# Softmax weights as fp16 pairs, turned by DMA and not by TensorE, in an attention block on Trainium2

**Trace summary.** The page is one execution under the profiler, slowest core; times in us unless marked ns, Lnnn a source line. Parts: engine busy times, 40 slices in busy tenths (PEclk is TensorE's granted clock), DMA queues, the critical chain, the costliest instruction groups (busy, mean ns, idle before and its releaser), DMA issues.

```text
span 1261.3 us, 21390 instructions
## 1 busy us (share of the span) xinstructions
PE 1214.9 (96%) x6220; PEld 1001.3 (79%) x6220; DVE 834.5 (66%) x1932; ACT 589.3 (47%) x1129; POOL 467.6 (37%) x511
## 2 busy tenths in 40 slices
PE   7999999999999999999999999999999998999998
PEld 3878878878788788787887887878878875777776
DVE  6566657764666577646565776465657769888886
ACT  3355545543555455435554554355545553323212
POOL 2443433234434332344343323443433213444421
PEclk9999999999999999999999999999999999999999
DMA  8110001011100010111000101110000051232132
GB/s 279 44 58 26 17 18 51 1 36 37 58 27 17 18 51 1 36 36 59 27 17 18 51 1 36 36 58 27 17 1 1 1 144 39 65 71 66 50 95 78
DMA packets 93391, 55.71 MB, mean 44 GB/s; under 512 B 29820, under 2 KB 82556, under 8 KB 93276
## 3 DMA queue, kind: packets, MB, share of 16 engines
q1 hardware_dynamic: 90588, 49.45, 13.7%
q10 hardware_dynamic: 2688, 4.84, 1.1%
HBM read 52.17 MB, written 2.10 MB: 43 GB/s over the span
## 4 chain that ended last, share of the span: by engine, by line
PE 79%; DVE 12%; issue 4%; ACT 2%; DMA 1%; POOL 1%; DVEq 0%; ACTq 0%; POOLq 0%
PE ps L1067 17%; PE ps L1069 16%; PE ps L1068 16%; PE ps L1178 9%; PE ps L1189 5%; PE ps L1191 5%; PE ps L1190 5%; DVE znib L976 2%; PE ps L1275 1%; PE ps L1276 1%; PE ps L1277 1%; DVE znib L972 1%; DVE dif L978 1%; DVE act L1018 1%; PE ps L1077 1%
## 5 line engine op out<-in xcount | busy, mean ns | idle before, releaser
L507 POOL TENSOR_SCALAR probs<-probs,inv 128x128 f32<-128x128 f32 (+7 forms) x256 | 195.4, 767 | 525.3 <-DVE inv L886 524.5
L642 ACT ACTIVATE probs<-probs,shift,consts 128x128 f32<-128x128 f32 (+7 forms) x256 | 222.1, 868 | 85.2 <-DVE shift L881 80.2
L926 DVE TENSOR_TENSOR pt_lo<-ps,pt_hi 128x512 fp32r<-128x512 f32 x288 | 196.4, 684 | 33.0 <-ACT pt_hi L668 31.8
L668 ACT ACTIVATE pt_hi<-ps 128x512 fp32r<-128x512 f32 x288 | 169.3, 591 | 54.5 <-PE ps L1178 53.8
L874 DVE CUSTOM_DVE_ANT_0 probs<-ps,sdist 128x128 f32<-128x128 f32 (+7 forms) x256 | 191.9, 750 | 2.0 <-PE ps L1069 1.2
L1178 PE MATMUL ps<-ident,probs 128*128 128x128 f32 x1152 | 174.9, 274 | 7.8 <-DVE pt_lo L926 7.2
L1178 PEld LDWEIGHTS ps<-ident,probs 128*128 128x128 f32 x1152 | 142.2, 140 | 47.4 <-DVE pt_lo L926 9.9
L1067 PE MATMUL ps<-k_hi,q_hi 128*128 128x512 f32 (+4 forms) x384 | 148.9, 388 | 2.8 <-DVE low L874 2.8
L1069 PE MATMUL ps<-k_hi,q_lo 128*128 128x512 f32 (+4 forms) x384 | 131.4, 342 | 0.0
L1068 PE MATMUL ps<-k_lo,q_hi 128*128 128x512 f32 (+4 forms) x384 | 131.2, 342 | 0.0
L1069 PE MATMUL ps<-h_hi,w_lo 128*128 128x512 f32 x320 | 126.2, 395 | 4.0 <-issue 4.0
(11 more groups left out here) (131 smaller groups left out, 2274.7 us busy)
## 6 DMA issues: line engine op xcount, KB each, us to landing
w_raw<-w_qkv_dram SPq DMA_DIRECT2D x80, 256.0 KB, 2.9
wo_raw<-w_o_dram SPq DMA_DIRECT2D x8, 1024.0 KB, 5.3
wmod<-w_mod_dram ACTq DMA_DIRECT2D x4, 1024.0 KB, 9.4
q<-gate_q_dram SPq DMA_DIRECT2D x40, 64.0 KB, 2.3
q<-up_q_dram SPq DMA_DIRECT2D x40, 64.0 KB, 3.5
qd<-down_q_dram SPq DMA_DIRECT2D x10, 256.0 KB, 3.2
x<-x_dram SPq DMA_DIRECT2D x8, 256.0 KB, 3.8
wmod<-w_mod_dram SPq DMA_DIRECT2D x2, 1024.0 KB, 6.5
```

The source lines that it names most:

```text
L507: pool.tensor_scalar(rows, rows, inv[:, i % 2, g:g + 1], 1.0, ALU.mult, ALU.mult).then_inc(normed, 1)
L642: nc.scalar.activation(rows, rows, ACT.Exp, scale=consts[:, 2, hd, g:g + 1], bias=shift[:, i % 2, g:g + 1], accum_out=rowsum[:, i % 2, g:g ...
L668: nc.scalar.activation(pt_hi[:, b % PT, :], ps[:, T_BANK + b % 2, :], ACT.Copy).then_inc(pt_hi_done, 1)
L926: dve.tensor_tensor(pt_lo[:, b % PT, :], ps[:, T_BANK + b % 2, :], r32(pt_hi[:, b % PT, :]), ALU.subtract).then_inc(pt_split, 1)
```

**Timings so far.**

| what | before |
|---|---|
| time, median of 3 runs | 1265.92 us |
| span of the profiled execution, first to last instruction | 1261.3 us |
| TensorE busy (matmul) | 1214.9 us, 96% |
| TensorE weight loads, overlapping | 1001.3 us, 79% |
| VectorE busy | 834.5 us, 66% |
| ScalarE busy | 589.3 us, 47% |
| GpSimd busy | 467.6 us, 37% |
| granted TensorE clock, mean | 0.998 |
| chain that ended last | TensorE 79%, VectorE 12% |
| data moved by DMA | 55.71 MB, 44 GB/s mean |

**Reference program.**

```python
qkv = hidden_states @ w_qkv
q = qkv[..., :NH * D].reshape(B, S, NKV, G, D)          # NH 32, NKV 8, D 128, S 1024, G 4
k = qkv[..., NH * D:NH * D + NKV * D].reshape(B, S, NKV, D)
v = qkv[..., NH * D + NKV * D:].reshape(B, S, NKV, D)
scores = jnp.einsum('bqhgd,bkhd->bhgqk', q, k) * scale
...
bias = -slopes[:, :, None, None] * sqrt_dist
bias = jnp.where(rel[None, None] >= 0, bias, -jnp.inf)
attn = jax.nn.softmax(scores + bias[None], axis=-1)
out = jnp.einsum('bhgqk,bkhd->bqhgd', attn, v).reshape(B, S, NH * D)
return out @ w_o
```

**Modification.** The weights of a softmax row are multiplied by the reciprocal times 2^15 and written by GpSimd as an fp16 high part, and VectorE writes the fp16 low part from the same row. Two transposing DMAs per head, one for each part, issued from SyncE, put them into a double-buffered tile with keys on the partitions. v is kept as two fp16 parts too, scaled by a factor computed from a bound; the product with v is still three matmuls for each block, now of fp16 operands. TensorE's transposes, the copy by ScalarE and the subtraction by VectorE of each transposed block are gone. The rows live in three slots instead of a tile for all four heads. The loop over pairs is pipelined: the first projections and scores of a pair are issued in the last units of the pair before, and the last pair stands outside the loop. The weight ring has two slots instead of four, with a buffer of its own for v's weights.

```diff
@@ buffers
-    v_hi = place("v_hi", [P, 2, NT, D], F32R)
-    v_lo = place("v_lo", [P, 2, NT, D], F32R)
-    probs = place("probs", [P, 2, G, S], F32)
-    pt_hi = place("pt_hi", [P, PT, G * P], F32R)
-    pt_lo = place("pt_lo", [P, PT, G * P], F32R)
+    v16 = place("v16", [P, 2, 2, NT, D], F16)
+    rows = place("rows", [P, ROW_SLOTS, S], F32)
+    p16 = place("p16", [P, ROW_SLOTS, 2 * S], F16)
+    pt = [place("pt_even", [P, 2 * (NT - 1), G, P], F16), place("pt_odd", [P, 2 * NT, G, P], F16)]
...
@@ SyncE
+TURNS = [(0, 0), (1, 0), (0, 1), (1, 1), (2, 0), (3, 0), (2, 1), (3, 1)]
...
+            def turn(it, n, g, part):
+
+                h, i = n * G + g, n % NT
+                slot, w, ns = ROW_SLOT[h % HEADS], (n % NT + 1) * P, n % NT + 1
+                sp.wait_ge(p_lo_done if part else p_hi_done, it * HEADS + (h + 1))
+                alone(sp)
+                if g == 0 and part == 0:
+                    sp.wait_ge(pv_done, it * UNITS + (n + 1))
+                    alone(sp)
+                sp.dma_start_transpose(pt[i % 2][:, part * ns:(part + 1) * ns, g, :],
+                                       p16[:, slot, part * w:(part + 1) * w]).then_inc(rows_turned[slot], 16)
...
+                for g, part in TURNS:
+                    if there:
+                        turn(it, nxt, g, part)
+                    if (g, part) == (1, 1) and uses:
+                        load_use(it, uses[0])
...
@@ GpSimd
-                def normalise(hd, i, g):
-                    pool.wait_ge(inv_ready, it * (UNITS * G) + ((hd * NT + i) * G + g + 1))
-                    alone(pool)
-                    rows = probs[:, i % 2, g, 0:(i + 1) * P]
-                    pool.tensor_scalar(rows, rows, inv[:, i % 2, g:g + 1], 1.0, ALU.mult, ALU.mult
-                                       ).then_inc(normed, 1)
+            def weights_hi(it, n, g):
...
+                pool.tensor_scalar(inv_up[:, i % 2, g:g + 1], inv[:, i % 2, g:g + 1], P_SCALE, 1.0,
+                                   ALU.mult, ALU.mult).then_inc(inv_raised, 1)
+                pool.wait_ge(inv_raised, it * HEADS + (h + 1))
+                if slot_count(h):
+                    pool.wait_ge(rows_turned[slot], it * (32 * SLOT_TOTAL[slot]) + 32 * slot_count(h))
+                alone(pool)
+                pool.tensor_scalar(p16[:, slot, 0:w], rows[:, slot, 0:w], inv_up[:, i % 2, g:g + 1], 1.0,
+                                   ALU.mult, ALU.mult).then_inc(p_hi_done, 1)
...
@@ ScalarE
-                                nc.scalar.activation(pt_hi[:, b % PT, :], ps[:, T_BANK + b % 2, :], ACT.Copy
-                                                     ).then_inc(pt_hi_done, 1)
...
@@ VectorE
-                                dve.tensor_tensor(pt_lo[:, b % PT, :], ps[:, T_BANK + b % 2, :],
-                                                  r32(pt_hi[:, b % PT, :]), ALU.subtract).then_inc(pt_split, 1)
...
-                    dve.tensor_tensor(shift[:, i % 2, g:g + 1], low[:, i % 2, g:g + 1],
-                                      consts[:, 1, hd, g:g + 1], ALU.mult).then_inc(shift_ready, 1)
...
+            def weights_lo(it, n, g):
+                h, i = n * G + g, n % NT
+                slot, w = ROW_SLOT[h % HEADS], (i + 1) * P
+                dve.wait_ge(p_hi_done, it * HEADS + (h + 1))
+                dve.scalar_tensor_tensor(out=p16[:, slot, w:2 * w], in0=rows[:, slot, 0:w],
+                                         scalar=inv_up[:, i % 2, g:g + 1], in1=p16[:, slot, 0:w],
+                                         op0=ALU.mult, op1=ALU.subtract).then_inc(p_lo_done, 1)
...
@@ TensorE
-                def transpose_block(hd, i, s):
...
-                        ins = pe.transpose(ps[:, T_BANK + b % 2, g * P:(g + 1) * P],
-                                           probs[:, i % 2, g, s * P:(s + 1) * P], ident[:, :])
...
-                    o, v1, v2 = ps[:, O_BANK, :], v_hi[:, hd, s, :], v_lo[:, hd, s, :]
-                    p1, p2 = pt_hi[:, b % PT, :], pt_lo[:, b % PT, :]
...
+            def attend(it, n):
+                hd, i = n // NT, n % NT
+                ns, o = i + 1, ps[:, O_BANKS[n % 2], :]
+                for g in range(G):
+                    h = n * G + g
+                    pe.wait_ge(rows_turned[ROW_SLOT[h]], it * (32 * SLOT_TOTAL[ROW_SLOT[h]]) + 32 * (slot_count(h) + 1))
...
+                for s in range(ns):
+                    v1, v2 = v16[:, hd, 0, s, :], v16[:, hd, 1, s, :]
+                    p1, p2 = pt[i % 2][:, s, :, :], pt[i % 2][:, ns + s, :, :]
                     pe.matmul(o, v1, p1, start=(s == 0), stop=False)
                     pe.matmul(o, v1, p2, start=False, stop=False)
                     ins = pe.matmul(o, v2, p1, start=False, stop=(s == i))
...
+            def unit(it, n, final):
...
+                if i < NT - 1:
+                    score(it, n + 1, 0)
+                    score(it, n + 1, 1)
+                    if not (final and fill_q(hd, i)[1] == N):
+                        project(it, *fill_q(hd, i))
+                    score(it, n + 1, 2)
+                    score(it, n + 1, 3)
+                    if n > 0:
+                        output_product(it, n - 1)
+                    if fill_v(hd, i):
+                        project(it, *fill_v(hd, i))
+                    attend(it, n)
...
```

More of the change, by code:

```diff
@@ L54 @@
 UNITS = 2 * NT
-BLOCKS = NT * (NT + 1)
-A, B = 0, 1
+HEADS = UNITS * G
+P_SCALE = 2.0 ** 15
+V_TOP = 2.0 ** 15
+H_BOUND = 22.63
+TINY = 1e-30
+A, B, N = 0, 1, 2
 GATE_BANK = 0
@@ L64 @@
 MOD_BANK = 6
[L65 to L71, removed]
+FILL_BANK, Y_BANK = 5, 7
+O_BANKS = (4, 6)
 NORM_PARTS = [[slice(0, 4), slice(4, 8)], [slice(0, 8)]]
@@ L76 @@
 LNF = 4
[L77 to L98, removed]
@@ L121, in score_slots @@
[L121 to L146, removed]
@@ L149, in group_bank, with fill_q, fill_v @@
[L149 to L155, removed]
+def fill_q(hd, i):
+    return ("q", hd, i, 1) if i < G else ("q", hd + 1, i - G, 0)
+def fill_v(hd, i):
+    return ("v", A, i + 2, 0) if hd == A and i + 2 < NT else None
+GROUPS = [("v", A, 0, 0), ("v", A, 1, 0)]
+for _hd in (A, B):
+    for _i in range(NT):
+        GROUPS.append(fill_q(_hd, _i))
+        if fill_v(_hd, _i):
+            GROUPS.append(fill_v(_hd, _i))
+    GROUPS += [("k", _hd + 1, 0, 0), ("k", _hd + 1, 0, 1)]
@@ new lines @@
+NF = len(GROUPS)
+EARLY = 6
+EARLY_GROUPS = GROUPS[-EARLY:]
+EARLY_BANKS = (1, 2, 3, 5, 6, 5)
+USES = [g for g in GROUPS if g[0] == "q" or (g[0] == "k" and g[3] == 0)]
+NU = len(USES)
+EARLY_USES = 5
+RING = 2
+ROW_SLOT = [h % 3 for h in range(HEADS - 4)] + [0, 1, 2, 1]
+ROW_SLOTS = 3
+TURNS = [(0, 0), (1, 0), (0, 1), (1, 1), (2, 0), (3, 0), (2, 1), (3, 1)]
+SLOT_TOTAL = [ROW_SLOT.count(s) for s in range(ROW_SLOTS)]
+def group_index(kind, hd, n, half):
+    if (kind, hd, n, half) in GROUPS:
+        return GROUPS.index((kind, hd, n, half))
+    return GROUPS.index((kind, N, n, half)) - NF
@@ L158, in score_width, with last_user @@
+def last_user(h):
+    before = [b for b in range(h - HEADS, h) if ROW_SLOT[b % HEADS] == ROW_SLOT[h % HEADS]]
+    return before[-1]
 def score_width(i):
@@ L323, in build @@
     s_biased = sem("s_biased")
-    shift_ready = sem("shift_ready")
     exp_done = sem("exp_done")
     inv_ready = sem("inv_ready")
[L327 to L330, removed]
+    inv_raised = sem("inv_raised")
+    p_hi_done = sem("p_hi_done")
+    p_lo_done = sem("p_lo_done")
+    rows_turned = [sem(f"rows_turned{i}") for i in range(ROW_SLOTS)]
     pv_done = sem("pv_done")
@@ L421, in _ @@
-            sp.wait_ge(s_done, PAIRS * UNITS * G)
+            load_use(0, -5)
+            load_use(0, -4)
+            load_wv(0)
+            for r in range(-3, 1):
+                load_use(0, r)
+            load_wo(0, A)
+            load_use(0, 1)
+            for g, part in TURNS:
+                turn(0, 0, g, part)
+            def unit(it, n, final):
+                nxt = n + 1
+                there = nxt < UNITS or not final
+                uses = [r for r in loads_in(n) if not final or r < NU - EARLY_USES]
+                for g, part in TURNS:
+                    if there:
+                        turn(it, nxt, g, part)
+                    if (g, part) == (1, 1) and uses:
+                        load_use(it, uses[0])
+                    if (g, part) == (3, 1) and len(uses) > 1:
+                        load_use(it, uses[1])
+                if n == 1:
+                    load_wo(it, B)
+                if n == NT - 2 and not final:
+                    sp.wait_ge(proj_done, it * NF + (group_index("v", A, NT - 1, 0) + EARLY + 1))
+                    alone(sp)
+                    load_wv(it + 1)
+                if n == NT + 2 and not final:
+                    load_wo(it + 1, A)
@@ L422, in _ @@
+            with sp.Fori(0, PAIRS - 1) as it:
+                for n in range(UNITS):
+                    unit(it, n, False)
+            for n in range(UNITS):
+                unit(PAIRS - 1, n, True)
```

(253 more changed lines are left out.)

572 lines of the change are left out of this document (243 added, 329 removed).

**Effect.** The edit cost 5.7% of the run time.

The changed kernel takes 1339.59 us, median of four runs (1335.56 to 1342.29), beside 1266.1 us for the kernel before, measured again with it: a ratio of 1.0573, 95% interval 1.0544 to 1.0601. It is 73.5 us slower.

The account below looks back on a forecast made before the run. The prediction took TensorE to bound the attention. With its savings, VectorE close behind and some waits, a pair takes about 193 us, 62 less, four times: 1266 - 248 = 1018 us; predicted 1020 us, range 930 to 1190.

Parts of the forecast that it names:

- the serial chain: In attention: minimum, exponential, reciprocal, high part, low part, DMA, with three row slots for four heads; waits expected, no size given.
- The forecast pair: One pair of key heads in the changed kernel: 180 to 210 us expected, about 193 us, 62 less than before.
- TensorE bounds the kernel before: Attention before the change: matmuls busy 250 of 255 us a pair at full clock, VectorE 159, GpSimd 98.
- The transposes give back 44 us a pair: Transposes taken off TensorE: 174.9 us of busy time in all, 44 us a pair.
- The fp16 product gives 0 to 40 us a pair: 864 matmuls with v, about 400 ns each as fp32r: between no gain and 213 ns each, 0 to 40 us a pair.
- the 167 to 206 of the forecast: TensorE's time a pair, in us, left after the savings from transposes and fp16 products.
- VectorE stays near 155 us a pair, close behind TensorE, with some waits: VectorE in attention: loses 49 us a pair of old low parts, gains 54 us of new ones; waits expected.
- TensorE's clock: TensorE in attention: busy times taken at full clock, fp16 matmuls at best one column per cycle of the granted 2.4 GHz.
- The rival: Transposing DMAs run serially on their queue: 18.4 us a unit, 294 us a pair, 1422 us; chance of slower 0.16.
- the forecast's other case: DMA path: 128 transposing DMAs a pair, 19 MB in all, fit under 190 us if they overlap.

**Why the prediction was wrong.**

The main cause of the loss is VectorE's program order. The change put a step of GpSimd (high part) between two steps of VectorE (reciprocal and low part) of the same head, and VectorE's instructions come in an order in which it stands until GpSimd has finished: 57 us in a pair of key heads that lasts 270.7 us. The scores of the next unit wait behind that. Moving only the low parts of the third and fourth head (and the fourth's reciprocal) later in VectorE's order, in 14 of 16 units and with all work kept, took the kernel from 1339.6 to 1261.1 us, which is more than the whole loss of 73.5 us.

The step of the prediction that failed is twofold: it expected the waits of the serial chain to cost little beside TensorE, and it took TensorE's savings from the length of single matmuls. The forecast pair was 193 us, the measured one 270.7. Of these 78 us some 23 lie in the savings of TensorE (a pair could come down to about 216 us, see below), the other 55 in TensorE's waits and in the lower clock that came with them.

Point by point:

- *TensorE bounds the kernel before.* Right: it is busy for 248 of 252.5 us of a pair, at a granted clock of 1.00.
- *The transposes give back 44 us a pair.* The term was mis-sized. It took 174.9 us of busy time, four pairs, from rows with a mean of 274 ns for each transpose. That mean is the time from start to end of one; the next starts long before. The timeline of the kernel before shows what they occupy, four of them (merged in one row) between the start at 498.08 and the next matmul at 498.44:

```profile
497.38 0.40 PE L1189 MATMUL ps<-pt_hi,v_hi 128*128 128x512 f32 x1
497.62 0.40 PE L1190 MATMUL ps<-pt_lo,v_hi 128*128 128x512 f32 x1
497.85 0.40 PE L1191 MATMUL ps<-pt_hi,v_lo 128*128 128x512 f32 x1
498.08 0.60 PE L1178 MATMUL ps<-ident,probs 128*128 128x128 f32 x4
498.44 0.47 PE L1189 MATMUL ps<-pt_hi,v_hi 128*128 128x512 f32 x1
```

  That is 0.09 us each. Summed from start to start over a pair, the 288 transposes take 29 us, not 44.
- *The fp16 product gives 0 to 40 us a pair.* The same misreading: 400 ns is the length of one matmul, but fp32r matmuls of 512 columns already start every 0.23 us (the rows above), and the fp16 ones every 0.22 us in the timeline of the changed kernel:

```profile
551.63 0.39 PE L1362 MATMUL ps<-pt_odd,v 128*128 128x512 f16 x1
551.85 0.38 PE L1363 MATMUL ps<-pt_odd,v 128*128 128x512 f16 x1
552.07 0.38 PE L1364 MATMUL ps<-pt_odd,v 128*128 128x512 f16 x1
```

  From start to start, the products with v of a pair went from 52 to 44 us. So a pair bound by TensorE could fall to about 252.5 - 29 - 8 = 216 us (an estimate; it holds the 5 us in which TensorE stood before), not to the 167 to 206 of the forecast. In the kernel with the later low parts and one DMA per head TensorE was busy for 217 us of a pair, at a clock of 0.99. The forecast pair of 193 us lay below what this work takes on TensorE.
- *VectorE stays near 155 us a pair, close behind TensorE, with some waits.* The work was nearly right (162.5 us), the waits were not: a pair of 193 us leaves VectorE some 38 us to stand in, and it stood for 108 us of a pair. It had idled 95 us of a pair before, too, but then TensorE was the bound and the idle time cost nothing. Once the chain passes through VectorE in every unit, its waits count: with the low parts moved later it waited 38.6 us for the high part instead of 57.1, and the pair fell by 22 us. Leaving out most of the low part's work also gained (1254.4 us), because it shortens the same chain.
- *TensorE's clock.* The forecast took rows at full clock. The granted clock fell to 0.92 in the stretch of a pair. In 602 to 612 us of the changed kernel, TensorE was busy for 3.0 of 10 us and the granted clock averaged 0.67, a mix of the two levels of 1.2 and 2.4 GHz; in 540 to 562 us, busy for 20.2 of 22, it was 1.00. In the runs in which TensorE waited less the clock came back (0.96 with the low parts moved later, 0.99 with one DMA per head as well), and its busy time for the same matmuls fell from 229 to 217 us a pair. So some 12 us of the longer pair came with the waits.
- *The rival: transposes one after another on their queue, at 2.3 us each, 1422 us.* Right in kind, wrong in size and in place. They land after 2.7 us, but the next is issued as little as 1.2 us after the last, and with the loads of weights they keep SyncE's queue busy for 169 us of a pair. So the forecast's other case, that they fit under 190 us, held, and they cost time all the same: GpSimd waited 14.2 us a pair for a row slot whose transposes had not landed, and VectorE stood behind it. With one DMA per head instead of two, and twice the bytes in each, that wait fell to 0.7 us and the changed kernel took 1301.1 us, 38.5 less. Bytes are hardly part of it: with only the first block moved in each DMA it took 1325.0 us. The Trainium skill, "VectorE: DVE Perf Modes", section "The three transpose paths", gives 1309 ns for a DMA transpose of 128x128 (bf16). In the trace of the kernel that moves one such block in each DMA, one held the queue for 1.15 us and landed after 2.3, so the figure lies between the two; up to 8 blocks held it for 1.20 us and landed after 2.7, so the price here is for each DMA much more than for each block.

The two gains add up. With the later low parts and one DMA per head the kernel took 1218.2 us, 3.8% less than the kernel before (ratio 0.9616, interval 0.9596 to 0.9637); the sum of the two gains alone would have given 1222.6. That is where the expected gain went: TensorE's savings of some 37 us a pair (its busy time fell from 248 to 217, at a clock of 0.99) were hidden behind the chain of VectorE and GpSimd and behind the transposes that hold the row slots. What stays open: how the 108 us of VectorE's waits share between the chain and what TensorE causes in turn. The runs change them together. Not tested by a run: the weight ring of two slots instead of four (GpSimd waited 9.7 us a pair for weights in the changed kernel, and 11.6 in the kernel of 1218.2 us), more than three row slots, and the pipelined loop.

**What to carry to other kernels.**

The mean time of a pipelined matmul is its length from start to end (274 ns for a transpose here); what removing it is worth is read from start to start in the timeline (0.1 us). Before work is taken off the engine that sets the pace, follow the chain that then becomes the longest through each engine's program order, and put other work between two steps of one engine that have another engine's step between them. Idle time that cost nothing behind a busy TensorE can become the bound once TensorE has less to do. A new transfer that fits its queue can still cost time, if a buffer comes free only when it lands; and transposing DMAs cost by their number first (two per head instead of one: 38.5 us; their bytes: 14.6).

**What the runs showed of the hardware that was not expected.**

- A transposing DMA holds SyncE's queue 1.15 us (median) for one block of 128 columns, 1.20 us for up to 8 blocks and 1.30 us for up to 16, and lands 2.3, 2.7 and 3.4 us after its issue (medians).
- VectorE's low part (two inputs in SBUF) next to a GpSimd instruction with two inputs takes about twice as long. Of 896 columns, the seven that overlapped one took 2.21 to 2.25 us, the other 25 took 1.15 us (above: 2.21 us at 552.35, beside GpSimd's w_lo from 552.34). The subtraction that it replaced read one input from PSUM and kept to 669 to 694 ns. The Trainium skill, "SBUF — State Buffer", section "Who interferes with whom", says that a VectorE instruction with two SBUF inputs contends with a GpSimd instruction that reads SBUF, and that the order of issue decides which one is held up; the trace agrees, and both ways round. In the seven cases above both start within 0.02 us of each other, and VectorE's takes longer. In eight others GpSimd's high part of 896 columns, with one input, starts 0.35 to 0.40 us behind a low part: the low part keeps its 1.15 us, and GpSimd's step takes 1.63 to 1.68 us instead of the 1.01 of the other 24 (above: 1.63 us at 549.95, beside the low part from 549.55).
